# Token mixer: LayerNorm, state rounding and halo copies on ScalarE, GpSimd's products ahead of its row scaling

### What does this kernel compute?

```
xp = x @ W_in.T ; x_in, x_gate = split(xp)          # 256 -> 2 x 512
u  = silu(causal depthwise conv(x_in, 4 taps) + cb)
Bu = u @ W_B.T                                      # 512 -> 64
h_t = 0.95 * h_(t-1) + 0.05 * Bu_t                  # scan over the tokens
y  = (hs @ W_C.T + D_vec * u) * silu(x_gate)
z  = y @ W_out.T + x
x  = (z - mean(z)) * rsqrt(var(z) + 1e-5) * g + b
```

### Which lines change?

- ScalarE in place of VectorE copies the three halo columns into xin and keeps the tail for the next block.
- The factor 0.05 is multiplied into w_b once, by GpSimd at the start; the scan reads the PSUM bank directly.
- ScalarE rounds the state to fp32r, after its second gate chunk; VectorE still subtracts to get the low part.
- The rows are normalised by ScalarE, right behind that, as z * rstd + shift in four activations; VectorE computes shift = -mean * rstd.
- GpSimd computes rstd first, then the four gate products, and then the row scaling and bias, which stood ahead of the products.

```
--- before.py
+++ after.py
@@ -123,6 +123,7 @@
         mean_var = sb("tm_mean_var", [P, TB, 2])
         var_eps = sb("tm_var_eps", [P, TB])
         rstd = sb("tm_rstd", [P, TB])
+        shift = sb("tm_shift", [P, TB])
         conv_tail = sb("tm_conv_tail", [P, UNITS, IC, HALO])
         state_tail = sb("tm_state_tail", [P, UNITS])
         ring_a = [ctx.enter_context(nc.psum_tensor(f"tm_ring_a{i}", [P, BLK], F32)) for i in range(A_RING)]
@@ -158,10 +159,11 @@
         w_split = sem("tm_w_split")
         halo_in = event("tm_halo_in", UNITS)
         conv_step = event("tm_conv_step", UNITS * IC * HALO)
-        tail_kept = event("tm_tail_kept", UNITS)
         u_ready = event("tm_u_ready", UNITS * IC)
-        scanned = event("tm_scanned", UNITS)
-        h_split = event("tm_h_split", UNITS * 2)
+        w_b_scaled = sem("tm_w_b_scaled")
+        h_rounded = event("tm_h_rounded", UNITS)
+        h_split = event("tm_h_split", UNITS)
+        shift_ready = event("tm_shift_ready", UNITS)
         w_c_rounded = sem("tm_w_c_rounded")
         w_c_split = sem("tm_w_c_split")
         stat_step = event("tm_stat_step", UNITS * STAT_PER)
@@ -278,11 +280,18 @@
             pool.wait_ge(set_up, 3)
             pool.wait_ge(norm_rows_in, 32)
 
-            def norm_rows(rnd, u):
-
-                l, b = place(u)
+            pool.wait_ge(w_b_in, 32)
+            for l in range(L):
+                pool.tensor_scalar(w_b[:, l], w_b[:, l], INP, 1.0, ALU.mult, ALU.mult).then_inc(w_b_scaled, 1)
+
+            def scale_of(rnd, u):
+
                 pool.wait_ge(stat_step.sem, stat_step.at(rnd, (u + 1) * STAT_PER))
                 pool.tensor_tensor(rstd[:], var_eps[:], minus_half[:], ALU.pow).then_inc(rstd_ready.sem, 1)
+
+            def norm_rows(rnd, u):
+
+                l, b = place(u)
                 rows = resid[b] if l < L - 1 else done[b]
                 if l == L - 1:
 
@@ -301,7 +310,7 @@
 
             def unit(rnd, u, first, last):
                 if u >= 1 or not first:
-                    norm_rows(rnd, u - 1)
+                    scale_of(rnd, u - 1)
                 y = act_u[u % 2]
 
                 for c in range(IC):
@@ -309,16 +318,22 @@
                     pool.wait_ge(a_drained.sem, a_drained.at(rnd, u * A_PER + GATES + c + 1))
                     pool.tensor_tensor(y[:, c, :], y[:, c, :], gate[:, c, :],
                                        ALU.mult).then_inc(y_ready.sem, 1)
+                if u >= 1 or not first:
+                    norm_rows(rnd, u - 1)
                 if u == 1 and not last:
 
                     pool.wait_ge(emb_added.sem, emb_added.at(rnd, 2))
                     gather(rnd + 1)
 
-            run(pool, unit, norm_rows)
+            def finish(rnd, u):
+                scale_of(rnd, u)
+                norm_rows(rnd, u)
+
+            run(pool, unit, finish)
 
         @block.scalar
         def _(act):
-            for ev in (a_drained, u_ready):
+            for ev in (a_drained, u_ready, halo_in, h_rounded, z_hat_ready):
                 act.sem_inc(ev.sem, ev.start)
             act.dma_start(conv_w[:], d["conv_w"]).then_inc(columns_in, 16)
             act.dma_start(conv_b[:], d["conv_b"]).then_inc(columns_in, 16)
@@ -354,12 +369,22 @@
                     act.activation(x_whole[:, k, :], bank, func, **columns(k))
                     act.activation(x_hi[b][:, k, :], bank, func, **columns(k)).then_inc(a_drained.sem, 1)
 
+            def normalise(rnd, u):
+
+                act.wait_ge(rows_ready.sem, rows_ready.at(rnd, u * TB))
+                if place(u - 1)[0] < L - 1:
+                    act.wait_ge(a_full.sem, a_full.at(rnd, (u + 1) * A_PER))
+                act.wait_ge(shift_ready.sem, shift_ready.at(rnd, u + 1))
+                for t in range(TB):
+                    act.activation(z_hat[:, t, :], z[:, t, :], ACT.Identity, scale=rstd[:, t:t + 1],
+                                   bias=shift[:, t:t + 1]).then_inc(z_hat_ready.sem, 1)
+
             def unit(rnd, u, first, last):
                 l, b = place(u)
                 par, n = u % 2, u * A_PER
 
                 act.wait_ge(conv_step.sem, conv_step.at(rnd, u * IC * HALO))
-                act.wait_ge(tail_kept.sem, tail_kept.at(rnd, u))
+                act.activation(xin[:, :, 0:HALO], conv_tail[:, u], ACT.Copy).then_inc(halo_in.sem, 1)
 
                 act.wait_ge(d_full.sem, d_full.at(rnd, (u - 1) * D_PER))
                 for c in range(IC):
@@ -368,6 +393,9 @@
                     act.activation(act_u[par][:, c, :], ring_a[(n + c) % A_RING][:], ACT.Identity,
                                    scale=conv_w[:, l, c, TAPS - 1:TAPS])
                     take(rnd, n + c, xin[:, c, HALO:])
+                act.wait_ge(a_drained.sem, a_drained.at(rnd, n + IC))
+                act.wait_ge(halo_in.sem, halo_in.at(rnd, u + 1))
+                act.activation(conv_tail[:, u], xin[:, :, BLK:], ACT.Copy)
                 for c in range(IC):
                     act.wait_ge(conv_step.sem, conv_step.at(rnd, (u * IC + c + 1) * HALO))
                     act.activation(act_u[par][:, c, :], act_u[par][:, c, :], ACT.Silu,
@@ -380,6 +408,13 @@
                 act.wait_ge(y_ready.sem, y_ready.at(rnd, u * IC))
                 for c in range(IC):
                     take(rnd, n + GATES + c, gate[:, c, :], ACT.Silu)
+                    if c == 1:
+
+                        act.wait_ge(c_full.sem, c_full.at(rnd, u * C_PER))
+                        act.wait_ge(c_drained.sem, c_drained.at(rnd, u * C_PER + 1))
+                        act.activation(hs_split[:], hs[:], ACT.Copy).then_inc(h_rounded.sem, 1)
+                        if u >= 1 or not first:
+                            normalise(rnd, u - 1)
                 if u == UNITS - 1 and last:
                     return
                 if u == 0 or u == UNITS - 1:
@@ -394,13 +429,12 @@
             round_weights(0)
             take_inputs(0, -1)
             act.wait_ge(columns_in, 16 * 5)
-            run(act, unit, lambda rnd, u: None)
+            act.wait_ge(tails_zero, 2)
+            run(act, unit, normalise)
 
         @block.vector
         def _(dve):
-            for ev in (emb_added, c_drained, d_drained, halo_in, conv_step, tail_kept, scanned,
-                       stat_step, z_hat_ready, x_split,
-                       h_split):
+            for ev in (emb_added, c_drained, d_drained, conv_step, stat_step, shift_ready, x_split, h_split):
                 dve.sem_inc(ev.sem, ev.start)
             dve.memset(conv_tail[:], 0.0).then_inc(tails_zero, 1)
             dve.memset(state_tail[:], 0.0).then_inc(tails_zero, 1)
@@ -419,8 +453,6 @@
             def convolve(rnd, u):
                 l, par = u // B, u % 2
 
-                dve.wait_ge(tail_kept.sem, tail_kept.at(rnd, u))
-                dve.tensor_copy(xin[:, :, 0:HALO], conv_tail[:, u]).then_inc(halo_in.sem, 1)
                 dve.wait_ge(halo_in.sem, halo_in.at(rnd, u + 1))
                 for c in range(IC):
                     dve.wait_ge(a_drained.sem, a_drained.at(rnd, u * A_PER + c + 1))
@@ -430,25 +462,24 @@
                             dve.wait_ge(conv_step.sem, conv_step.at(rnd, (u * IC + c) * HALO + j))
                         dve.scalar_tensor_tensor(out=acc, in0=xin[:, c, j:j + BLK], scalar=conv_w[:, l, c, j:j + 1],
                                                  in1=acc, op0=ALU.mult, op1=ALU.add).then_inc(conv_step.sem, 1)
-                dve.tensor_copy(conv_tail[:, u], xin[:, :, BLK:]).then_inc(tail_kept.sem, 1)
 
             def recur(rnd, u):
                 n = u * C_PER
                 dve.wait_ge(c_full.sem, c_full.at(rnd, n + 1))
 
-                dve.tensor_scalar(hs[:], ring_c[n % C_RING][:], INP, None, ALU.mult).then_inc(c_drained.sem, 1)
-                dve.wait_ge(c_drained.sem, c_drained.at(rnd, n + 1))
-                dve.tensor_tensor_scan(hs[:], decay[:], hs[:], state_tail[:, u:u + 1], ALU.mult,
-                                       ALU.add).then_inc(scanned.sem, 1)
-                dve.wait_ge(scanned.sem, scanned.at(rnd, u + 1))
-                dve.tensor_copy(hs_split[:], hs[:]).then_inc(h_split.sem, 1)
-                dve.wait_ge(h_split.sem, h_split.at(rnd, 2 * u + 1))
+                dve.wait_ge(h_split.sem, h_split.at(rnd, u))
+                dve.tensor_tensor_scan(hs[:], decay[:], ring_c[n % C_RING][:], state_tail[:, u:u + 1], ALU.mult,
+                                       ALU.add).then_inc(c_drained.sem, 1)
+
+            def split_state(rnd, u):
+                dve.wait_ge(h_rounded.sem, h_rounded.at(rnd, u + 1))
                 dve.tensor_tensor(hs_split[N:], hs[N:], hs_split[N:].bitcast(F32),
                                   ALU.subtract).then_inc(h_split.sem, 1)
                 dve.tensor_copy(state_tail[:, u:u + 1], hs[:, BLK - 1:])
 
             def row_stats(rnd, u):
                 b = place(u)[1]
+                dve.wait_ge(z_hat_ready.sem, z_hat_ready.at(rnd, u * TB))
```

(29 more changed lines are left out.)

2 lines of the change are left out of this document (removed).

### What does the profiler show before the change?

How to read it: one execution, slowest core, us unless ns; L and a number is a source line. 1 busy time by engine, 2 the same in 40 slices (tenths; PEclk the granted TensorE clock), 3 DMA queues, 4 the chain that set the end, 5 groups by cost and what they waited for, 6 DMA issues and landing times. The chain is left out here.

```text
span 3497.9 us, 59508 instructions
## 1 busy us (share of the span) xinstructions
PE 3074.4 (88%) x14262; PEld 2213.8 (63%) x14262; DVE 2647.1 (76%) x5066; ACT 1914.2 (55%) x3559; POOL 2058.1 (59%) x2617
## 2 busy tenths in 40 slices
PE   6889989989679999999999999999989999688297
PEld 4666666766446666666666666666666666466176
DVE  6988888888677777787787777778778778465654
ACT  4444444444256666666667667666666666300164
POOL 3545456444437777777677777777777767500154
PEclk9999999999789999999999999999999999899599
DMA  3000000000100000000000000000000000333144
GB/s 121 25 7 25 1 19 13 7 7 0 59 8 11 11 11 10 13 9 11 11 11 14 9 9 15 9 10 13 9 12 13 9 10 9 105 127 115 57 117 95
DMA packets 70839, 100.36 MB, mean 29 GB/s; under 512 B 16224, under 2 KB 48224, under 8 KB 70240
## 3 DMA queue, kind: packets, MB, share of 16 engines
q1 hardware_dynamic: 52320, 74.24, 7.1%
q0 software_dynamic: 7680, 12.72, 1.8%
q10 hardware_dynamic: 10496, 9.51, 0.8%
HBM read 62.50 MB, written 33.95 MB: 28 GB/s over the span
## 5 line engine op out<-in xcount | busy, mean ns | idle before, releaser
L1195 ACT ACTIVATE at_e<-at_ps_s 128x512 f32<-128x512 f32 (+3 forms) x1280 | 672.6, 530 | 413.5 <-PE at_ps_s L1301 390.8
L1089 POOL TENSOR_TENSOR at_e_lo<-at_e,at_e_hi 128x512 fp32r<-128x512 f32 x512 | 694.7, 1364 | 254.2 <-ACT at_e_hi L1199 207.2
L1265 DVE TENSOR_REDUCE at_part_max<-at_ps_max 128x1 f32<-128x512 f32 x768 | 519.9, 684 | 143.4 <-PE at_ps_max L1373 137.8
L1373 PE MATMUL at_ps_max<-at_k_hh,at_q_hl 128*128 128x512 f32 (+3 forms) x1280 | 503.2, 409 | 75.1 <-DVE at_k_lo L1246 43.3
L1280 DVE TENSOR_TENSOR at_e_lo<-at_e,at_e_hi 128x512 fp32r<-128x512 f32 (+3 forms) x768 | 511.1, 666 | 72.7 <-POOL at_e_hi L1106 69.1
L1106 POOL TENSOR_SCALAR at_e_hi<-at_e 128x512 fp32r<-128x512 f32 (+3 forms) x768 | 477.1, 621 | 145.5 <-POOL at_e L1102 97.3
L1300 PE MATMUL at_ps_s<-at_q_hl,at_k_hh 128*128 128x512 f32 (+3 forms) x1280 | 479.0, 374 | 40.0 <-ACT at_e_hi L1199 21.7
L1312 PE MATMUL at_ps_o<-at_e_hi,at_v_lo 128*66 128x512 f32 (+3 forms) x1280 | 474.3, 371 | 0.8 <-POOL at_e_hi L1106 0.8
L1315 PE MATMUL at_ps_o<-at_e_lo,at_v_hi 128*66 128x512 f32 (+3 forms) x1280 | 464.9, 363 | 10.2 <-DVE at_e_lo L1280 8.9
L1301 PE MATMUL at_ps_s<-at_q_hm,at_k_lo 128*128 128x512 f32 (+3 forms) x1280 | 470.3, 367 | 0.0
L1313 PE MATMUL at_ps_o<-at_e_hi,at_v_hi 128*66 128x512 f32 (+3 forms) x1280 | 462.2, 361 | 0.0
(11 more groups left out here) (247 smaller groups left out, 5863.8 us busy)
## 6 DMA issues: line engine op xcount, KB each, us to landing
attention_t<-at_o_sb SPq DMA_DIRECT2D x128, 128.0 KB
ro_o_slab<-attention_t SPq DMA_DIRECT2D x8, 2048.0 KB, 11.0
ex_w_up<-in_w_up SPq DMA_DIRECT2D x8, 768.0 KB, 4.0
ex_w_dn<-in_w_dn SPq DMA_DIRECT2D x8, 768.0 KB, 5.9
tm_done<-in_w_in SPq DMA_DIRECT2D x8, 512.0 KB, 5.2
h_mixed<-tm_done SPq DMA_DIRECT2D x8, 512.0 KB, 2.8
la_rows<-h_mixed SPq DMA_DIRECT2D x8, 512.0 KB, 4.6
ro_rows<-h_mixed SPq DMA_DIRECT2D x8, 512.0 KB, 5.2
```

Source lines behind the costliest of these rows:

```text
L1089: pool.tensor_tensor(e_lo[sn % E_RING][:, off:], e[sn % E_RING][:, off:], e_hi[sn % E_RING][:, off:].bitcast(F32), ALU.subtract).then_inc( ...
L1195: act.activation(e[sn % E_RING][:, off:], ps_s[sn % S_RING][:, off:], ACT.Exp, scale=SCALE).then_inc(e_ready.sem, 1)
L1265: dve.tensor_reduce(part_max[:, i, u:u + 1], ps_max[n % MAX_RING][:, 0:w], AX.X, ALU.max).then_inc(max_read.sem, 1)
L1373: pe.matmul(ps_max[n % MAX_RING][:, 0:w], q_hl[hn][:, i * P:(i + 1) * P], k_hh[hn][:, u * QB:u * QB + w], start=True, stop=True).then_inc( ...
```

### What were the times without the change?

| | before |
|---|---|
| measured, median | 3501.36 us |
| profiled execution: its time / its span | 3499.62 us / 3497.9 us |
| token mixer, about | first 910 us of the span |
| 500 to 600 us: PE / DVE / ACT / POOL busy | 92.06 / 87.56 / 45.05 / 55.94 us |
| granted TensorE clock, same stretch | 0.98 of full speed |
| from one unit's convolutions to the next's (529.35 to 556.57 us) | 27.2 us |

### Faster or slower?

Slower: a run takes 2.1% more time than it did.

The changed kernel takes 3575.60 us (median of four runs, 3574.32 to 3577.57), against 3503.39 us before in the same comparison. The ratio is 1.0207, 95% interval 1.0189 to 1.0225: slower by 72 us. The profiled execution has a span of 3575.8 us.

The account below looks back on a forecast made before the run. VectorE, nearly always busy, and TensorE, feeding the gates without a pause, were taken to bound the mixer. A loss of 1.1 us per unit on 31 units, about +34 us, gave 3535 us; the other side was 3485 us.

Parts of the forecast that it names:

- Little to gain from an unloaded VectorE: Mixer gates: taking normalisation, scale, rounding and halo copies off VectorE frees at most about 0.4 us of a 27.2 us unit.
- Row scaling beside the convolutions: Mixer convolutions: about 7 us of GpSimd work overlaps them; they lose 2.6 us more, about 1.1 us reaching the drains.
- The step that failed: Input splits: row scaling used to run during them and moves behind the products; no loss was priced for the splits.
- The rest unchanged: Kernel outside the 1.1 us lost per mixer unit: no change in time, so 3535 us in all.
- ScalarE's place in the chain: ScalarE between second and third gate: rounding 0.6 us, rows 1.8 us; first input drain late, 0.3 to 0.4 us lost.

### Why the prediction had the sign and missed the size

The change made the kernel 2.07% slower (interval 1.89 to 2.25), 3575.60 against 3503.39 us. **The main cause is GpSimd's new order (its gate products ahead of its row scaling), by way of collisions with VectorE's input splits and convolutions.** With that order as the only change the kernel took 3572.0 us, ratio 1.0206, as much as with all of it. With all of the change and the four gate products cut to an eighth of their columns, it took 3473.7 us: same order, same waits, and no loss. The order is not the only way into the collision: with GpSimd's old order and the rest of the change the kernel still took 3547.4 us. The prediction said 3535 us. It had the direction and half of the size.

1. **Little to gain from an unloaded VectorE: right as far as it was tested.** The prediction said that the normalised rows were ready only 0.4 us after TensorE's last gate chunk, so that less work on VectorE could give at most that. VectorE did get lighter, 451.7 us busy of 600 instead of 529.0, and no unit became shorter. In the run with short products, which spares collisions as well, most steady units took 26.8 us from scan to scan instead of 27.2. Beside the new GpSimd order, the moves to ScalarE changed the time by nothing that can be measured (3572.0 us without, 3575.6 us with them, overlapping intervals of the ratios).

2. **Row scaling beside the convolutions: right in kind, too large in the sum for this term.** The prediction took the convolutions to lose 2.6 us more than before per unit, of which 1.1 us would reach the end. They lost 1.3 us more (10.6 to 11.9 us for twelve). The twelve had 7.3 us of row scaling beside them in the unit read, as forecast, and lost about 3.0 us against the 8.9 us of twelve undisturbed ones, not 4; before the change they already lost 1.7 us, not 1.3. With the row scaling cut to an eighth the kernel took 3543.8 us, about 1 us a unit less than with the whole change, and the convolutions took 2.5 us less: only a part of what they lose reaches the end, as the prediction had it.

3. **The step that failed: the sum had no term for the input splits.** The prediction let only the convolutions meet more GpSimd work, and took the splits to be rid of the row scaling. But in the new order the first two products start as soon as their skip (the term D_vec * u) is added, which is right when VectorE splits the next unit's inputs into high and low parts, and the whole next unit waits for these. The pair of splits went from 1.93 to 3.02 us, and back to 1.42 us with the products cut to an eighth. In one steady unit the splits ended at 583.24 us, 0.56 us after GpSimd's second product (579.73 + 2.95), and one undisturbed split takes 0.68 us: the second split can hardly have worked while the product ran. The skip's multiply-add just before reads one operand from PSUM and kept its 0.74 us under the same products. The Trainium skill's page "SBUF — State Buffer", section "Who interferes with whom", says that a VectorE instruction with two SBUF inputs contends with a GpSimd instruction that reads SBUF; these rows agree, the 0.74 us of the one-input form included. By the section "SBUF: two separate sides" of the same page of the Trainium skill the one that starts first keeps the other out for its whole length; the second split agrees, but with GpSimd's old order put back one split took 4.09 us beside GpSimd instructions of 0.73 to 1.27 us each, so a split can be kept out by several in a row.

4. **A second missing term: TensorE's clock.** With the longer split TensorE idled 2.36 us ahead of a unit instead of 1.23 us, and in 19 of the last 24 units instead of 3 ScalarE's first drain then came late, over 1.8 us after the unit's first matmul. Where it was latest, the granted clock was 0.50 for 5.3 us, the lower of the two levels (1.2 GHz), with twelve matmuls done in the time of 24. The mean delay to the first drain rose by 0.6 us. Eight matmuls of no use in each unit, placed in that idle time, held the granted clock at 0.99 instead of 0.94 over 300 to 900 us and took about 14 us of the 72 away (3560.0 us). That "Idle/cold" is 1.2 GHz and "Busy/warm" 2.4 GHz is what the Trainium skill's page "TensorE: Matmul & The Clock Gate", section "What's actually happening", states of the levels; the granted clocks 0.50 and 1.00 fit.

5. **A third missing term: the fetch of embedding rows.** In one unit of each of the first three rounds GpSimd fetches the next round's rows, for 11.5 us. The fetch now stands behind the row scaling as well, and the next reciprocal root behind the fetch: VectorE waited 5.0, 5.5 and 3.7 us for it, where it had not waited before (with the new order as the only change it waited 1.9 us in each). These three units became 21.1 us longer together, the other 28 by 2.2 us each. About 14 us of the loss come from here, an estimate from the three waits; no run tested it alone.

6. **"The rest unchanged": wrong at both ends of the mixer, in small.** At the start TensorE waits 12.7 us for w_b, whose scaling on GpSimd stands behind the wait for the rows of g and b (24.3 us); the first scan comes 5.8 us later. At the end, the last products no longer stand behind a row scaling, and the mixer ends 4.9 us sooner after its last scan (27.2 instead of 32.0 us). The two are of like size and opposite sign. The stages behind the mixer took 5.4 us less in the profiled execution, which no run explains.

Taken over 23 steady units, a unit became 2.5 us longer: 0.6 us by the late first drain, 1.3 us by the convolutions, 0.9 us between the first input drain and the finished splits, and 0.5 us more from the rows to the drain, less 0.8 us that came back between convolutions and rows. Two of the 23 are units with the fetch; without them the mean is 2.1 us. The prediction had 1.1 us.

**The forecast on ScalarE's place in the chain was too simple as well.** It priced ScalarE's work right (0.62 us for the rounding and 2.06 us for the rows, forecast 0.6 and 1.8), gave the late input drains behind it 0.3 to 0.4 us a unit, and left that out of the sum. With GpSimd's old order put back and the rest of the change kept, the kernel took 3547.4 us, ratio 1.0144. There the splits begin closer behind GpSimd's row scaling (4.54 us in one unit read, 4.89 us before the change), and in 10 of 23 steady units the pair took 4.6 us or more; in another unit, which stood alike up to the splits, it took 2.1 us, and what decides is not shown. So the two halves of the change are not additive: each by itself brings a collision, and both together cost no more than the new order alone.

**Moving the products was no cure.** Held back until the splits were done, they gave VectorE its 1.3 us pair and TensorE its clock, and the convolutions took 13.8 us instead of 11.9; the time stayed at 3573.9 us.

What stays open: the run with short products lies 30 us below the kernel before. It also spares collisions that the kernel before had, and leaves TensorE no wait for the products (some 5 us in 600 before). How much of the 30 us is the lighter VectorE was not separated.

### What carries over to other kernels?

Before the order of GpSimd's work is changed, list for each piece which VectorE instruction will run beside it, and price each that has two SBUF inputs and that somebody waits for. The same piece of GpSimd work a step earlier can cost more than the wait that it saves. List too what comes behind it on GpSimd, as the fetch did here. Taking work off an engine that is 88% busy gains nothing where another engine ends at the same moment. And where TensorE waits longer than before, look at the granted clock of the matmuls behind the wait, since the wait may be paid for there a second time.

### What did the runs show that was not expected?

- Two input splits of 0.68 us each took 4.69 us together, while GpSimd ran at its best (2.49 us for two products); in another unit with the same offsets to GpSimd's work, equal to within 0.01 us, the same pair took 2.09 us.
- A GpSimd row scaling of 6.3 us grew to 8.3 us beside the convolutions: both engines lose.
- VectorE's normalisation, 0.61 us in the median beside the row scaling, took 0.41 us where only the order of GpSimd was new.
- An idle time of 2.35 us ahead of a unit was followed by a stretch at a clock of 0.50 in some units and by none in others (first drains of 2.96 us and 1.67 us behind the same idle time).
